# Matmuls of the identity by the couplings, into unread PSUM columns, in every stage of a recurrence

### What does this kernel compute?

```python
def _derivative(q, p, drive, coupling, bias):
    i_couple = jnp.tanh(q) @ coupling.T              # 512 x 512
    dq = q - q ** 3 / 3.0 - p + drive + i_couple + bias
    dp = EPSILON * (q + ALPHA - BETA * p)
    return (dq, dp)
# 64 steps of RK4 (4 derivatives each), q0 = p0 = cond, drive = x[:, t], q and p clipped to +-20
x = x + q_trace
scale, shift = split(cond @ W_emb + b_emb)
qkv = (rms_norm(x, g_norm) * (1.0 + scale) + shift) @ W_qkv     # 512 x 1536
q, k = rms_norm(q, g_q), rms_norm(k, g_k)            # 16 heads of 32
o = softmax(q @ k.T * d ** -0.5) @ v
x = x + o + o @ W_out
```

### Which lines change?

`fill` issues matmuls of `ident_16` by 256 columns of `coup_hi` into columns 128 to 383 of PSUM bank 0; nothing reads them. From stage 17 on, one piece is issued at the head of a stage, if the stage before had fewer than 3 halves of projections, once the first half of the previous output has been gathered, and two pieces (four in stages 17 and 18) between the corrections and the couplings of the new change.

```diff
+        ps_fill = psum[:, 0, 128:512]
...
+        def halves_at(slot):
+
+            runs = [(-1, slot - SHIFT_AT + QKV_AT)] + at(slot)
+            return sum(halves_before(i - QKV_AT + 1, tile) - halves_before(i - QKV_AT, tile) for tile, i in runs if i >= QKV_AT)
...
+        FILL_FROM, FILL_MORE, FILL_PIECE = 17, 2, 256
...
+                def fill(pieces):
+
+                    for _ in range(pieces):
+                        pe.matmul(ps_fill[:, 0:FILL_PIECE], ident_16[:, :], coup_hi[:, 0, 0:FILL_PIECE],
+                                  start=False, stop=True, skip_group_check=True)
...
+                if n >= FILL_FROM and halves_at(n - 1) < 3:
+                    pe.wait_ge(input_ready, 2 * n + 1)
+                    fill(1)
                 pe.wait_ge(input_ready, 2 * n + 2)
                 t, k = divmod(n - MOVED_FROM, STAGES)
                 if t >= 1:
                     mm = products(coup_lo, tanh_moved[t % 2], [k], range(C), after=(moved_ready, t))
                     if k == C - 1:
                         mm.then_inc(moved_used, 1)
+                if n >= FILL_FROM:
+                    fill(2 + FILL_MORE * (n < FILL_FROM + 2))
                 products(coup_hi, tanh_delta, first, first, after=(delta_ready, 2 * n + 1))
```

### What does the profiler show before the change?

How to read it: one execution, slowest core, us unless ns; L and a number is a source line. 1 busy time by engine, 2 the same in 40 slices (tenths; PEclk the granted TensorE clock), 3 DMA queues, 4 the chain that set the end, 5 groups by cost and what they waited for, 6 DMA issues and landing times.

```text
span 474.7 us, 22544 instructions; the slowest of 8 cores (471.0 to 474.7 us)
## 1 busy us (share of the span) xinstructions
PE 437.9 (92%) x6496; PEld 337.8 (71%) x6496; DVE 426.2 (90%) x2641; ACT 324.7 (68%) x1698; POOL 294.4 (62%) x628
## 2 busy tenths in 40 slices
PE   0498999999999999999999999999999996799995
PEld 0498778777777777777777777777787774577773
DVE  2899999999999999999999999999999976899951
ACT  1457775687879887887778687868785856365641
POOL 2338875367788688767676778677787661023343
PEclk9999999555555555555555555555555579799999
DMA  7980000000011002000200020002000102533531
GB/s 174 312 309 12 3 4 3 8 21 4 3 36 37 4 5 68 5 3 4 69 4 3 5 68 6 3 4 70 3 4 20 53 2 74 171 114 111 179 113 66
DMA packets 10411, 25.60 MB, mean 54 GB/s; under 512 B 1712, under 2 KB 1712, under 8 KB 9904
## 3 DMA queue, kind: packets, MB, share of 16 engines
q1 hardware_dynamic: 9712, 23.60, 15.8%
q10 hardware_dynamic: 576, 0.56, 0.4%
HBM read 15.77 MB, written 8.39 MB: 51 GB/s over the span
## 4 chain that ended last, share of the span: by engine, by line
PE 56%; DVE 19%; issue 9%; ACT 8%; DMA 4%; POOL 2%; ACTq 0%; POOLq 0%; SPq 0%; DVEq 0%
PE psum L556 19%; PE psum L544 18%; DVE psum L1111 5%; PE psum L665 5%; DVE tanh_delta L1134 4%; DVE stage_out L1092 4%; ACT qk_sq L768 2%; PE psum L622 2%; PE psum L470 2%; PE psum L642 2%; PE psum L563 2%; DMA coup_f<-coup_T 2%; PE psum L507 2%; DVE known L1145 2%; PE psum L631 2%
## 5 line engine op out<-in xcount | busy, mean ns | idle before, releaser
L556 PE MATMUL psum<-tanh_delta,coup_hi 128*128 128x16 f16 x4096 | 151.3, 175 | 5.2 <-DVE tanh_delta L1134 3.2
L556 PEld LDWEIGHTS psum<-tanh_delta,coup_hi 128*128 128x128 f16 x4096 | 129.7, 104 | 14.9 <-DVE tanh_delta L1134 6.7
L832 ACT ACTIVATE tanh_f<-stage_out 128x32 f32<-128x32 f32 x384 | 73.2, 228 | 66.7 <-DVE stage_out L1092 64.5
L556 PEld LDWEIGHTS psum<-tanh_moved,coup_lo 128*128 128x128 f16 x1000 | 61.0, 126 | 71.4 <-issue 61.2
L1092 DVE TENSOR_TENSOR stage_out<-psum,known 128x32 f32<-128x32 f32 x512 | 86.2, 191 | 5.5 <-PE psum L556 1.1
L1384 POOL TENSOR_TENSOR pd_part<-p_part,drive 128x64 f32<-128x64 f32 x192 | 59.7, 324 | 48.7 <-ACT p_part L818 48.5
L556 PE MATMUL psum<-tanh_moved,coup_lo 128*128 128x16 f16 x1000 | 77.2, 188 | 0.7 <-DVE stage_out L1092 0.4
L544 PE MATMUL psum<-wqkv_lo,xg_hi 128*128 128x512 f32 (+1 forms) x114 | 74.6, 681 | 0.0
L544 PE MATMUL psum<-wqkv_hi,xg_lo 128*128 128x512 f32 (+1 forms) x125 | 73.2, 633 | 0.0
L1111 DVE SCALAR_TENSOR_TENSOR psum<-stage_out,psum 128x64 f32<-128x64 f32 x320 | 71.5, 223 | 0.8 <-DVE stage_out L1092 0.5
L544 PE MATMUL psum<-wqkv_hi,xg_hi 128*128 128x512 f32 (+1 forms) x132 | 71.7, 608 | 0.0
(11 more groups left out here) (160 smaller groups left out, 944.9 us busy)
## 6 DMA issues: line engine op xcount, KB each, us to landing
x_all<-v_scratch SPq DMA_DIRECT2D x8, 512.0 KB, 4.4
v_scratch<-v_row SPq DMA_DIRECT2D x14, 256.0 KB
wqkv_f<-w_qkv SPq DMA_DIRECT2D x1, 3072.0 KB, 25.2
x_all<-x_T SPq DMA_DIRECT2D x4, 512.0 KB, 26.2
wemb_f<-w_emb SPq DMA_DIRECT2D x1, 2048.0 KB, 16.8
x_scratch<-x_row SPq DMA_DIRECT2D x8, 256.0 KB
x_in<-x_scratch SPq DMA_DIRECT2D x8, 256.0 KB, 4.7
out<-wemb_f SPq DMA_DIRECT2D x8, 256.0 KB, 4.3
```

The lines of the kernel that those rows point to most:

```text
L556: mm = pe.matmul(ps_chunk(chunk), w[:, k, chunk * P:(chunk + 1) * P], x[:, k, :], start=(anew and k == 0 and chunk % 2 == 0), stop=(k == C ...
L832: act.activation(tanh_of(n)[:, half], stage_in(n)[:, half], ACT.Tanh, scale=to_q[s]).then_inc(tanh_f32_ready, 1)
```

### What were the times without the change?

| | before |
|---|---|
| time, median of 3 | 476.22 us |
| time of the profiled execution | 476.27 us |
| its span, slowest core (core 5) | 474.7 us |
| spans of the 8 cores | 471.0 to 474.7 us |
| mean granted TensorE clock, cores 0 to 7 | 0.679, 0.679, 0.995, 0.678, 0.682, 0.675, 0.995, 0.741 |
| busy: PE, PEld, DVE, ACT, POOL | 437.9, 337.8, 426.2, 324.7, 294.4 us |
| chain that ended last, by engine | PE 56%, DVE 19%, issue 9%, ACT 8%, DMA 4% |

### What was expected?

The prediction took a per-stage loop over TensorE, VectorE and ScalarE as the bound, with TensorE packed at 1.2 GHz in three-half stages. 476 - 12 (fast clock) + 5 (3 delay, 2 slow start) = 469 us, range 461 to 500.

### What happened to the run time?

Change in run time: -1.3%.

| | before | after |
|---|---|---|
| time, median | 476.74 us (475.93 to 477.27, 4 runs) | 470.39 us (470.08 to 471.92, 4 runs) |
| ratio | | 0.9873, 95% interval 0.9850 to 0.9896 |
| span, slowest core | 474.7 us (core 5) | 468.5 us (core 2) |
| spans of the 8 cores | 471.0 to 474.7 us | 464.0 to 468.5 us |

The kernel is faster by 1.3%, 6.35 us. In some executions the cores of one die show a lower granted clock and take more than 1% longer; none of these eight is such a one, and where an experiment had some they are given apart and not compared. From the page after: the first line, then busy time and instructions of the engines, then from the 40 slices those of TensorE and the granted clock.

A forecast was written before the change was run, and what follows sets the result against it.

The forecast's parts named there:

- packs the stages with three half projections: Stages with three half projections: TensorE at 1.2 GHz has no wait left, 768 columns taking 0.79 us, period 1.41 us.
- at most 12 us are to be had: Loop, 239 stages: fast clock shortens the period from 1.41 to about 1.36 us, VectorE then limiting; at most 0.05 us each.
- the two pieces just fit: Between corrections and couplings: two pieces take 0.22 us of a 0.37 us wait at the fast clock; corrections need 0.11 to 0.17.
- 0.01 to 0.02 us of delay per stage, 3 us: Ahead of the couplings, every stage with fill: allowance for the fill delaying them at the fast clock, 3 us in all.
- 2 us for the slow start: First stages with fill, before TensorE's clock rises: an allowance of 2 us added to the time.
- The strongest way to the other side: Loop: fill raises the clock without holding it, slow stages cost 0.5 us more, 525 us; slower was given 0.32.
- the share of slow stages, a half: Loop, if the clock isn't held: half of the stages run at 1.2 GHz, about 55 us more.
- 9 us for the loop: Loop: the 12 us gain from the fast clock less the 3 us allowed for delay by the fill.

### Why was the prediction right, and which terms were off?

The main cause of the 6.35 us is that TensorE ran at 2.4 instead of 1.2 GHz in the loop, and that the matmuls that hold it there fit into a wait. With the pieces cut to 16 columns, everything else alike, the kernel took 482.18 us and its projections 0.58 us for 512 columns as before; with the fill ended at stage 63 it took 476.13 us: the last 32 stages with fill took 43.64 us where the kernel before took 45.54, and the stages behind them what they took before (44.67 and 44.68 us for the first 32). And with one piece of fill less, in the stretches where the clock was down, a stage took 1.63 us although the pieces were there. The kernel before took 476.63 us beside both.

- *TensorE runs at 1.2 GHz in the loop, also on cores with a granted clock near 1.0, and packs the stages with three half projections.* Right. Three halves took 0.79 us and take 0.57. The stages of this kind went from 1.434 to 1.373 us, those with a transpose too from 1.543 to 1.341 us. The prediction took this from a stretch of under 4 us around 83 us in the trace before, where the clock was up by itself; that stretch was a sample of the kernel to come. The Trainium skill, "TensorE: Matmul & The Clock Gate", section "What's actually happening", says that the throttled state is the default and recent activity releases it. The traces agree: before and after the change the first projections of the loop are slow on all cores, and the clock rose at 47 to 62 us with the fill, but without it at 80 to 81 us on five cores, at 138 on one, and on two only behind the loop (385 and 388). The mean of 0.995 on these two doesn't say that their clock was up: their record hadn't begun.
- *At the fast clock the stage period is 1.36 us, VectorE being the limit, and at most 12 us are to be had.* The ceiling held, but this is the term that was mis-sized: it stood in the sum with 12 us, and stages 31 to 255 gave 6.7 to 8.2 per core (317.0 to 317.8 us before, 309.5 to 310.8 after). After the change the stage mean is 309.74/224 = 1.383 us. The 1.36 was the mean of three stages, and a stage mean over the loop includes longer ones that no clock shortens: the 157 stages with two halves went only from 1.403 to 1.389 us. That VectorE bounds those stages was argued and not shown. It is busy 232.8 of the 240 us from 100 to 340 us, 97%, before as after, but ScalarE's tanh stands in the same loop, and no run tells the two apart. That TensorE no longer bounds them is shown: with one piece of fill less they were no shorter.
- *256 columns take 0.11 us at the fast clock and 0.21 at the slow one; the two pieces just fit; 0.01 to 0.02 us of delay per stage, 3 us.* The prices were right (0.33 us for three pieces, 0.81 us for four). The 3 us of delay weren't there: with one piece less, stages 63 to 127 took 87.64 us, with the full fill 87.67. With one piece more, 0.056 us per stage came on top. That the two pieces just fit was right.
- *2 us for the slow start.* Too small for the core that counts. On core 2 the clock came up at 61.4 us, after eight stages of 1.84 us, and stages 16 to 31 cost 3.2 us more than before; on the other seven 0.2 to 2.3 us. The slowest core paid most.
- *The strongest way to the other side: the activity raises the clock but doesn't hold it, 525 us.* It didn't happen with this fill, but the margin was thin. With one piece less per stage the clock came up 20 to 35 us later, fell again on every core, and the time was 475.65 us. The mechanism was real. Its price per stage was near: ahead of the rise, stages with three half projections and the full fill took 1.84 us instead of 1.43, 0.4 us more where 0.5 was expected. What was too high was the share of slow stages, a half: with one piece less the falls took 3.4 to 20 us per core, and on seven of eight cores more was lost by the late rise (3.1 to 5.1 us) than by the falls (under 1 us).

Net, the sum had 9 us for the loop where about 7.5 came, and 2 us for the slow start where the slowest core paid 3.2: 2.7 us too hopeful, both errors in one direction. That the time came out only 1.4 us above 469 is partly luck, owed to the rest of the two profiled executions: on their slowest cores the stretches ahead of stage 16 and after stage 255 were 0.4 and 1.3 us shorter after the change, which is within what the cores differ by in either kernel (90.3 to 91.9 us before and 89.8 to 92.8 after, behind stage 255) and isn't claimed for the change.

### What carries over to other kernels?

Where TensorE does short work in a loop, price it by the starts of one known matmul at different places of the trace: if the same columns take 0.57 us here and 0.79 there, the clock is a term of the sum, and a stretch where it was up by itself shows what the whole would be. A granted clock of 1.0 from the start of a trace on may be no record at all; the starts tell. Work that nobody reads can pay if the engine at the faster clock has a wait to hold it; measure both edges, since one piece less lost nearly the whole gain (mostly because the clock rose some 30 us later) and one more cost 13 us. Expect the gain only in stages that TensorE bounds, and count the slow start on the slowest core.

### What did the hardware show?

- The granted clock is recorded from its first change on, and what the page and its means print ahead of that, 1.0, is no measurement. In the kernel before, core 2 has a mean of 0.995 because its record begins at 384.7 us, 4 us behind the last stage; its 512 columns at 199.80 us take 0.58 us, as on core 5, where the record says 0.5. After the change core 2's record begins at 61.6 us, and a window ahead of it shows 1.00 where three halves take 0.79 us. The first three lines are of the kernel before, core 2; the last is the window from 47 to 60 us of core 2 after the change (busy time of each engine, then the granted clock):

```profile
core 2: 471.0 us, clock 0.995
199.80 0.77 PE L544 MATMUL psum<-wqkv_hi,xg_hi 128*128 128x512 f32 x1
200.38 0.32 PE L556 MATMUL psum<-tanh_moved,coup_lo 128*128 128x16 f16 x4
...
47.00:60.00 13.00, 13.00 (x177) 9.97 (x176) 10.12 (x70) 7.58 (x38) 8.67 (x20) 1.00 0.01 3
```

  From its first entry on the record is right. Over the 48 core traces of the six kernels, 11,098 projections of 512 columns start in a recorded stretch, and all but 19 are fast or slow as it says (0.38 to 0.50 or 0.62 to 0.77 us long; nothing starts within 0.40 us of a slow one's start, and a projection behind a fast one starts after 0.24 us in the median); those 19 start within 0.4 us of a change. Of 2,198 that start ahead of the first entry, 2,180 are slow, and the others start in the last 0.4 us ahead of the rise. The Trainium skill, "TensorE: Matmul & The Clock Gate", section "Seeing it yourself", says that the clock events of a trace have been observed to be unreliable; the recorded changes of these traces are not, by the counts above.
- When the clock comes up differs between cores that run the same program with the same fill: 47 to 62 us after the change. The traces don't show what decides it.
- The wide matmuls gained most. The 16 couplings of 16 columns take 0.55 to 0.56 us instead of 0.57 to 0.62, and 512 columns of a projection 0.32 instead of 0.58 with their weight load. Core 5 after, the first fast projection, from 48.59 to 48.91 us:

```profile
48.59 0.48 PE L551 MATMUL psum<-wqkv_hi,xg_hi 128*128 128x512 f32 x1
48.91 0.28 PE L551 MATMUL psum<-wqkv_lo,xg_hi 128*128 128x256 f32 x1
```
